# Attention block: score matmuls and the tiles of the maxima issued two by two instead of one by one

## The chip, the cores and the metric

The kernel runs on one core of one Trainium2 chip. The metric is the device time of one execution in microseconds (us). Of the engines, PE (TensorE) does matmuls, PEld is its weight load, DVE is VectorE, ACT is ScalarE, POOL is GpSimd, and SP issues the DMAs.

## What is computed

Cross-attention with 16 heads of 32, then a gated feed-forward layer, on x of shape 8 x 1024 x 512 and a context of the same shape:

```python
q, k, v = split(layernorm(x) @ Wq.T), split(ctx @ Wk.T), split(ctx @ Wv.T)
scores = where(mask, q @ k.T / sqrt(32), -inf)
x = x + (softmax(scores) @ v) @ Wo.T
xn = layernorm(x); x_prev = xn shifted by one row
xr, xk = mu_r * xn + (1 - mu_r) * x_prev, mu_k * xn + (1 - mu_k) * x_prev
out = x + sigmoid(xr @ W_r.T) * (square(relu(xk @ W_k.T)) @ W_v.T)
```

The change touches the attention stage alone: `softmax(scores) @ v`.

## The kernel before

There are three stages, `project` (q, k, v), `attend` (attention and the product with Wo) and `finish` (feed-forward). `attend` works on 32 groups of four heads, each in two halves of 512 queries, so on NH = 64 halves, called n.

A half has U = 32 units u, each one head (u % 4) by 128 keys (u // 4). For one unit PE computes the scores of 128 keys by 512 queries in one matmul (L742, `unit`) into one of RING = 3 PSUM banks `score`, and ACT turns them into probabilities with Exp (L873). The rows of q and k are stacked with low halves, a mask row and two rows that hold the row maximum of each query, so that the maximum is already taken off when Exp reads the score.

The maxima have to be known one half ahead. So PE also computes the same scores for half n + 1 in the other layout (128 queries by 512 keys, 32 tiles per half; L57 in `tile_of_scores`, called by `fill`) into one of MRING = 4 banks `m_bank` (the trace calls them v), and DVE reduces each tile to its maximum (L887, `take`). When the 32 tiles of a half are done, one transpose on PE (L789, one more fill, called a turn) brings the maxima into rows, DVE splits them in two, and SP stores them into the stack. A half thus has 33 fills in most cases.

PE's order is written out by hand in its program. For every u it issues one score, then the fills that `fills_at(n, u)` deals to that u (mostly one; two at the last unit of a half). After u = 3, 11, 19 and 27 comes a gather (L754, probabilities times v for eight units, 32 matmuls in tiles of 32 columns), after u = 19 also the sums of the probabilities (L769). This splits a half into four stretches of eight scores, which are named here by their units: A is 4 to 11, B is 12 to 19, C is 20 to 27 (the turn stands in it, at u = 23), and D is 28 to 31 with 0 to 3 of the next half (nine tiles of maxima).

Three waits tie PE to ACT and DVE inside a stretch. They hang on the weight load of a matmul, and PE takes its instructions in their order. A score waits until Exp has read the score three before it:

```python
if place(n, u) >= RING:
    pe.wait_ge(read_out, place(n, u) - (RING - 1))
```

A fill waits until DVE has taken the fill four before it (`m_free`, L778). A gather waits for Exp of the last unit of its own eight, which lies four units back (L751). POOL adds up probabilities beside all that (L839, L844).

In half n = 62 the transposes of Wo follow four of the units (`WO_BEHIND`).

Of the kernel before, what the change touches and what calls it, by code (L numbers as in the profile page):

```python
# [54 lines left out]
def tile_of_scores(nc, bank, q_stack, k_stack, t, k):  # L55
    h, qt, j = k // (TT * NB), k // NB % TT, k % NB
    return nc.tensor.matmul(bank[:], q_stack[0:STACK, t % 2, h, qt * P:(qt + 1) * P],  # L57
                            k_stack[0:STACK, h, j * BLK:(j + 1) * BLK], start=True, stop=True)
# [16 lines left out]
def products(nc, out, stat, mov, between=None):  # L75

    n = 0
    for c in range(C):
        for s, m in ((1, 0), (0, 1), (0, 0)):
            last = nc.tensor.matmul(out, stat(s, c), mov(m, c), start=n == 0, stop=n == 3 * C - 1)  # L80
            n += 1
            if between and n % 4 == 0 and n < 3 * C:
                between(n // 4 - 1)
    return last
# [440 lines left out]
def attend(nc, q_half, k_half, v_rows, mask_rows, inverse_rows, ident, attended, weights, nat, loaded, q_first, k_first,  # L525
# [12 lines left out]
    with ExitStack() as ctx:  # L538
# [6 lines left out]
        U = KC * HG  # L545
# [12 lines left out]
        RAW_AT = GATHER_AT - 1  # L558
        INVERT = 6
        LAST_TURN = 13  # L560
        WO_BEHIND = (16, 20, 24, 28)
        W = BLK // DH

        q_stack = [q_first, sb("q_stack", [P, NB, HG, BLK], F32R)]
# [46 lines left out]
        def place(n, u):  # L611

            return n * U + max(n - 1, 0) + u + (n > 0 and u >= BEFORE_SUMS)

        def sums_place(n):
            return place(n + 1, BEFORE_SUMS) - 1 if n + 1 < NH else place(n, U - 1) + 1
# [5 lines left out]
        def made(e):  # L622
            return e + 1 - FIRST

        def added(n):

            return ADDED if n < NH - 2 else ADDED - 1 - (n + 2 - NH)

        def adds_before(n):
            return min(n, NH - 2) * A + sum(STEPS * (added(t) - 1) for t in range(NH - 2, n))  # L630

        def fills_at(n, u):
            span = begin[n + 1] - begin[n]
            if n == NH - 2:
                if u == LAST_TURN:
                    return range(len(fills) - 1, len(fills))
                return range(begin[n] + u, begin[n] + u + 1) if u < span - 1 else range(0)
            return range(begin[n] + u * span // U, begin[n] + (u + 1) * span // U)
# [95 lines left out]
        @block.tensor  # L734
        def _(pe):
            def unit(n, u):
                p, h, kc = n // 2 % 2, u % HG, u // HG
                if u == 0 and n > 0:
                    pe.wait_ge(max_set, n * 32)
                if place(n, u) >= RING:  # L740
                    pe.wait_ge(read_out, place(n, u) - (RING - 1))
                nc.tensor.matmul(score[place(n, u) % RING][:], k_stack[p][0:STACK + 2, h, kc * P:(kc + 1) * P],  # L742
                                 q_stack[p][0:STACK + 2, n % 2, h, :], start=True, stop=True).then_inc(scored, 1)

            def gather(n, step):
                p = n // 2 % 2
                if step == 0:
                    pe.wait_ge(v_loaded[p], n // 4 * 16 + 16)
                    if n > 0:
                        pe.wait_ge(raw_made, n)  # L750
                pe.wait_ge(read_out, place(n, (step + 1) * PER - 1) + 1)  # L751
                for kc in range(CHUNKS * step, CHUNKS * (step + 1)):
                    for h in range(HG):
                        last = nc.tensor.matmul(out_bank[h * DH:(h + 1) * DH, :], v_in[p][:, kc, h * DH:(h + 1) * DH],  # L754
                                                prob[kc][:, h, :], tile_position=(0, h * DH),
                                                start=kc == 0, stop=kc == KC - 1)
                last.then_inc(gathered, 1)

            def make_sums(n, first=0, stop=None):

                bank = score[sums_place(n) % RING]
                parts = [acc[n % 2]] + prob[added(n):]
                if first == 0:
                    pe.wait_ge(pool_added, adds_before(n + 1))
                    pe.wait_ge(read_out, sums_place(n) - (RING - 1))
                for k, part in list(enumerate(parts))[first:stop]:
                    at = PARTLY if k == 1 and n < NH - 2 else 0
                    for h in range(HG):
                        last = nc.tensor.matmul(bank[h * DH:(h + 1) * DH, at:BLK], ones_block[:], part[:, h, at:BLK],  # L769
                                                start=k == 0, stop=k == len(parts) - 1, tile_position=(0, h * DH))  # L770
                if stop is None:
                    last.then_inc(scored, 1)

            def fill(e):
                kind, t, k = fills[e]
                bank, p = m_bank[e % MRING], t // 2 % 2
                if e - FIRST >= MRING:
                    pe.wait_ge(m_free, made(e) - MRING)  # L778
                if kind == "tile":
                    if k == 0 and t == 2:  # L780
                        pe.wait_ge(ones_set, 32)
                    if k == 0 and t > 1:
                        pe.wait_ge(q_loaded[p][t % 2], (t // 4 + p) * 48)
                    if k % (TT * NB) == 0 and t % 2 == 0:
                        pe.wait_ge(k_loaded[p][k // (TT * NB)], (t // 4 + p) * 64)
                    last = tile_of_scores(nc, bank, q_stack[p], k_stack[p], t, k)
                else:
                    pe.wait_ge(neg_made, t)
                    last = nc.tensor.transpose(bank[0:COLS, 0:P], neg_max[:], ident[:])  # L789
                last.then_inc(m_filled, 1)  # L790

            def turn_wo(c):
                if c == 0:
                    pe.wait_ge(loaded[0], 16)
                    pe.wait_ge(m_free, made(len(fills) - 1))
                for o in range(C):
                    last = nc.tensor.transpose(m_bank[c][:, o * P:(o + 1) * P], nat[0][:, o, c * P:(c + 1) * P], ident[:])
                last.then_inc(wo_turned, 1)

            pe.wait_ge(block_made, 1)  # L800
            for n in range(NH):
                for u in range(U):
                    unit(n, u)
                    for e in fills_at(n, u):
                        fill(e)
                    if u % PER == GATHER_AT - 1:
                        if u >= PER:
                            gather(n, u // PER - 1)
                        elif n > 0:
                            gather(n - 1, BLOCKS - 1)  # L810
                    if u == BEFORE_SUMS - 1 and n > 0:
                        make_sums(n - 1)
                    if n == NH - 2 and u in WO_BEHIND:
                        turn_wo(WO_BEHIND.index(u))
            singles = KC - added(NH - 1)
            make_sums(NH - 1, 0, singles)
            gather(NH - 1, BLOCKS - 1)
            make_sums(NH - 1, singles)
            pe.wait_ge(wo_low, C)
            pe.wait_ge(a_low, G)  # L820
            for tt in range(TT):
                products(nc, v_bank[tt][:], lambda s, c: a_half[s][:, c, tt * P:(tt + 1) * P],
                         lambda s, c: wo[s][:, c, :]).then_inc(o_done, 1)
# [623 lines left out]
```

## Time and profile before

| | us |
|---|---|
| median of 3 runs (lowest, highest) | 3071.38 (3070.5, 3071.43) |
| the profiled execution | 3070.95 |
| its span, first to last instruction | 3069.2 |
| `project` and the first maxima, up to the first score | 624 |
| `attend` up to its last scores | 1668 |
| the rest of `attend`, and `finish` | 777 |

| engine | busy us | share of the span |
|---|---|---|
| PE | 3012.7 | 98% |
| DVE | 2151.0 | 70% |
| POOL | 1747.0 | 57% |
| ACT | 1508.9 | 49% |

Busy time of PE is the time in which at least one matmul is in flight; a matmul of 512 columns has a record of about 0.40 us, but the next one starts about 0.23 us after it. So a busy PE says little of waits of a tenth of a microsecond. These are read from the start times in the timeline and from the starts of the weight loads.

### The profile page before, as it was taken

The page shows a single profiled execution, that of the slowest core. Times are in us where ns is not written, and L with a number is a line of the kernel's source. Part 1 is how long each engine was busy: PE and PEld are TensorE (multiplying, and loading weights), DVE is VectorE, ACT ScalarE, POOL GpSimd, SP SyncE. Part 2 cuts the span into 40 slices and gives each one's busy share as a digit, 9 for nine tenths or more (in the row PEclk, how much of TensorE's full clock was granted, in tenths as well). Part 3 has the DMA queues.
Part 4 walks back from the last instruction along what each step waited for, and adds up shares of the span by engine and source line. Part 5 has one row for each costly group of instructions (what it writes and reads, how often), then busy time and mean ns, then how long its engine had stood idle before and what let it go on. Part 6 is the DMA issues. An engine that isn't in the chain of part 4 may idle for free. (4 is left out here: it accounts for less than half of the span.)

```text
span 3069.2 us, 45726 instructions
## 1 busy us (share of the span) xinstructions
PE 3012.7 (98%) x16072; PEld 2001.7 (65%) x16072; DVE 2151.0 (70%) x3808; ACT 1508.9 (49%) x2857; POOL 1747.0 (57%) x769
## 2 busy tenths in 40 slices
PE   8999999989999999999999999999996999999999
PEld 6888888845555555555555555555545888888887
DVE  5544445677777777777777777787735776776775
ACT  3222222156666666666666666666653333333332
POOL 0000001069999999999999999999962122122120
PEclk9999999989999999999999999999998999999999
DMA  6555555553232323232323232323212223323221
GB/s 221 208 204 195 213 194 197 173 148 90 73 93 72 95 68 95 69 98 71 98 71 98 71 99 71 99 71 95 64 53 83 94 71 109 96 68 109 96 68 55
DMA packets 209879, 331.10 MB, mean 108 GB/s; under 512 B 40058, under 2 KB 74898, under 8 KB 209714
## 3 DMA queue, kind: packets, MB, share of 16 engines
q1 hardware_dynamic: 209716, 329.01, 35.4%
q8 instruction: 92, 1.51, 0.2%
q14 instruction: 71, 0.58, 0.1%
HBM read 209.20 MB, written 118.10 MB: 107 GB/s over the span
## 5 line engine op out<-in xcount | busy, mean ns | idle before, releaser
L887 DVE TENSOR_REDUCE part_max<-v 128x1 f32<-128x512 f32 x2002 | 1230.8, 678 | 358.5 <-PE v L57 358.5
L839 POOL TENSOR_TENSOR b_acc<-b_acc,b_prob 128x1024 f32<-128x1024 f32 x506 | 1189.2, 2391 | 0.0
L873 ACT ACTIVATE b_prob<-b_score 128x512 f32<-128x512 f32 x2048 | 1038.7, 624 | 261.5 <-PE b_score L742 255.4
L754 PE MATMUL b_out<-b_prob,b_v_in 128*32 128x512 f32 x4096 | 494.8, 601 | 0.0
L742 PE MATMUL b_score<-q_first,k_first 99*128 99x512 f32 x1024 | 422.3, 416 | 7.8 <-DMA q_first<-max_half 6.6
L742 PE MATMUL b_score<-b_q_stack,b_k_stack 99*128 99x512 f32 x1024 | 421.0, 417 | 1.4 <-ACT b_prob L873 1.3
L57 PE MATMUL v<-b_k_stack,b_q_stack 97*128 97x512 f32 x1024 | 405.5, 402 | 0.1
L57 PE MATMUL v<-k_first,q_first 97*128 97x512 f32 x978 | 387.8, 402 | 0.0
L839 POOL TENSOR_TENSOR b_acc<-b_prob 128x1024 f32<-128x1024 f32 x128 | 302.8, 2386 | 83.4 <-ACT b_prob L873 77.6
L742 PEld LDWEIGHTS b_score<-q_first,k_first 99*128 99x128 f32 x1024 | 194.2, 190 | 179.8 <-issue 106.5
L742 PEld LDWEIGHTS b_score<-b_q_stack,b_k_stack 99*128 99x128 f32 x1024 | 192.2, 188 | 181.0 <-issue 105.3
L358 POOL TENSOR_TENSOR a_rstd<-a_variance,a_power 128x4 f32<-128x4 f32 x14 | 14.2, 1011 | 456.0 <-DVE a_variance L426 456.0
L754 PEld LDWEIGHTS b_out<-b_prob,b_v_in 128*32 128x32 f32 x4096 | 107.3, 109 | 237.2 <-issue 177.4
L57 PEld LDWEIGHTS v<-b_k_stack,b_q_stack 97*128 97x128 f32 x1024 | 194.8, 190 | 43.9 <-DVE part_max L887 18.8
L57 PEld LDWEIGHTS v<-k_first,q_first 97*128 97x128 f32 x978 | 186.3, 191 | 39.8 <-DVE part_max L887 16.0
L1081 POOL TENSOR_TENSOR pair<-whole,pair 128x2048 fp32r<-128x2048 f32 x15 | 69.2, 4610 | 223.9 <-ACT pair L1173 212.2
L80 PE MATMUL v<-a_w,a_cT 128*128 128x512 f32 x768 | 184.4, 394 | 0.0
L80 PE MATMUL c_a<-c_xk,c_w 128*128 128x512 f32 x768 | 177.0, 389 | 2.2 <-issue 2.2
L80 PE MATMUL v<-c_w,c_kact 128*128 128x512 f32 x768 | 178.4, 391 | 0.0
L80 PE MATMUL c_a<-c_w,c_xr 128*128 128x512 f32 x768 | 177.4, 390 | 0.0
L80 PE MATMUL v<-q_first,pair 128*128 128x512 f32 x768 | 177.0, 389 | 0.0
L1085 POOL TENSOR_TENSOR c_rstd<-c_variance,c_power 128x4 f32<-128x4 f32 x16 | 16.1, 1008 | 276.2 <-DVE c_variance L1277 276.2
(140 smaller groups left out, 3538.7 us busy)
## 6 DMA issues: line engine op xcount, KB each, us to landing
q_half<-a_q_out SPq DMA_DIRECT2D x32, 1024.0 KB, 6.1
k_half<-pair SPq DMA_DIRECT2D x32, 1024.0 KB, 5.4
q_first<-q_half SPq DMA_DIRECT2D x96, 256.0 KB, 4.7
k_first<-k_half SPq DMA_DIRECT2D x192, 128.0 KB
b_q_stack<-q_half SPq DMA_DIRECT2D x96, 256.0 KB, 4.5
b_k_stack<-k_half SPq DMA_DIRECT2D x192, 128.0 KB
x_first<-in_x_dram SPq DMA_DIRECT2D x16, 1024.0 KB, 7.5
a_c_in<-in_ctx_dram SPq DMA_DIRECT2D x16, 1024.0 KB, 5.4
```

Source lines behind the costliest of these rows:

```text
L57: return nc.tensor.matmul(bank[:], q_stack[0:STACK, t % 2, h, qt * P:(qt + 1) * P], k_stack[0:STACK, h, j * BLK:(j + 1) * BLK], start=True ...
L80: last = nc.tensor.matmul(out, stat(s, c), mov(m, c), start=n == 0, stop=n == 3 * C - 1)
L358: nc.gpsimd.tensor_tensor(rstd[:], variance[:], power[:], ALU.pow).then_inc(rstd_made, 1)
L742: nc.tensor.matmul(score[place(n, u) % RING][:], k_stack[p][0:STACK + 2, h, kc * P:(kc + 1) * P], q_stack[p][0:STACK + 2, n % 2, h, :], st ...
L754: last = nc.tensor.matmul(out_bank[h * DH:(h + 1) * DH, :], v_in[p][:, kc, h * DH:(h + 1) * DH], prob[kc][:, h, :], tile_position=(0, h * DH),
L839: nc.gpsimd.tensor_tensor(total[:, heads, :], prob[0][:, heads, :] if kc == 1 else total[:, heads, :], prob[kc][:, heads, :], ALU.add).the ...
L873: nc.scalar.activation(prob[kc][:, h, :], score[place(n, u) % RING][:], ACT.Exp).then_inc(read_out, 1)
L887: nc.vector.tensor_reduce(part_max[t % 2][:, col, j:j + 1], bank[:], mybir.AxisListType.X, ALU.max).then_inc(m_free, 1)
L1081: nc.gpsimd.tensor_tensor(a_half[1][:], a_in[:], a_half[0][:].bitcast(F32), ALU.subtract).then_inc(a_low, 1)
L1085: nc.gpsimd.tensor_tensor(rstd[:], variance[:], power[:], ALU.pow).then_inc(rstd_made, 1)
```

## The change

In the loop over the units PE now takes two units at a time: score u - 1, score u, then the fills of u - 1 and those of u. Gathers, sums and the rest stand behind odd units already and stay there. `WO_BEHIND` moves by one because only odd units are now met. The number of instructions, the banks and the waits of each instruction stay as they were. The programs of ACT, DVE, POOL and SP are the same.

```diff
-        WO_BEHIND = (16, 20, 24, 28)
+        WO_BEHIND = (17, 21, 25, 29)
...
             for n in range(NH):
-                for u in range(U):
+                for u in range(1, U, 2):
+                    unit(n, u - 1)
                     unit(n, u)
-                    for e in fills_at(n, u):
-                        fill(e)
+                    for t in (u - 1, u):
+                        for e in fills_at(n, t):
+                            fill(e)
                     if u % PER == GATHER_AT - 1:
```

On PE, the end of a stretch B up to its gather; b_score rows are scores, v rows tiles of the maxima, b_out rows the gather. Before:

```order
L742 MATMUL b_score<-b_q_stack,b_k_stack 128x512 [waits b_read_out]
L57 MATMUL v<-b_k_stack,b_q_stack 128x512 [waits b_m_free]
L742 MATMUL b_score<-b_q_stack,b_k_stack 128x512 [waits b_read_out]
L57 MATMUL v<-k_first,q_first 128x512 [waits b_k_loaded0_0,b_q_loaded0_0,b_m_free]
L742 MATMUL b_score<-b_q_stack,b_k_stack 128x512 [waits b_read_out]
L57 MATMUL v<-k_first,q_first 128x512 [waits b_m_free]
L754 MATMUL b_out<-b_prob,b_v_in 32x512 [waits b_read_out]
```

And after, at the same place:

```order
L742 MATMUL b_score<-b_q_stack,b_k_stack 128x512 [waits b_read_out] x2
L57 MATMUL v<-b_k_stack,b_q_stack 128x512 [waits b_m_free] x2
L742 MATMUL b_score<-b_q_stack,b_k_stack 128x512 [waits b_read_out] x2
L57 MATMUL v<-k_first,q_first 128x512 [waits b_k_loaded0_0,b_q_loaded0_0,b_m_free]
L57 MATMUL v<-k_first,q_first 128x512 [waits b_m_free]
L754 MATMUL b_out<-b_prob,b_v_in 32x512 [waits b_read_out]
```

Behind the last score of the stretch there now stand two tiles of the maxima and no longer one; the tile that stood ahead of that score has moved behind it.

On PE, the start of a stretch D, from the gather of C on. Before:

```order
L754 MATMUL b_out<-b_prob,b_v_in 32x512 x7
L742 MATMUL b_score<-b_q_stack,b_k_stack 128x512 [waits b_read_out]
L57 MATMUL v<-k_first,q_first 128x512 [waits b_m_free]
L742 MATMUL b_score<-b_q_stack,b_k_stack 128x512 [waits b_read_out]
L57 MATMUL v<-k_first,q_first 128x512 [waits b_m_free]
```

And after:

```order
L754 MATMUL b_out<-b_prob,b_v_in 32x512 x7
L742 MATMUL b_score<-b_q_stack,b_k_stack 128x512 [waits b_read_out] x2
L57 MATMUL v<-k_first,q_first 128x512 [waits b_m_free] x2
L742 MATMUL b_score<-b_q_stack,b_k_stack 128x512 [waits b_read_out] x2
L57 MATMUL v<-k_first,q_first 128x512 [waits b_m_free] x3
```

The first tile of the stretch moved from behind the first score to behind the second, as in every stretch, and the two tiles of the half's last unit now end a run of three.

## Rows read from the trace of the kernel before

**Rows 1.** The page: busy shares in 40 slices, and TensorE's granted clock.

```profile
PE   8999999989999999999999999999996999999999
...
DVE  5544445677777777777777777787735776776775
ACT  3222222156666666666666666666653333333332
...
PEclk9999999989999999999999999999998999999999
```

**Rows 2.** Windows: us, busy of each engine, PEclk; then the turns by tile.

```profile
624.00:2292.00 1668.00, 1659.87 (x9728) 884.77 (x9728) 1270.40 (x2269) 1099.47 (x2172) 1568.84 (x696) 0.99 0.31 85
...
1401.34:1427.23 25.89, 25.89 (x155) 13.90 (x153) 20.16 (x37) 17.19 (x35) 24.78 (x12) 1.00 0.43 125
...
  L789 PE MATMUL v<-ident,neg_max x63: 272/273/278, 641.2 to 2250.6; 128*16 128x128 f32 x63
```

**Rows 3.** Timeline, PE and its weight loads, stretch B: start us, length us.

```profile
1417.32 0.50 PE L742 MATMUL b_score<-b_q_stack,b_k_stack 99*128 99x512 f32 x1
1417.65 0.40 PE L57 MATMUL v<-b_k_stack,b_q_stack 97*128 97x512 f32 x1
...
1420.48 0.39 PE L57 MATMUL v<-k_first,q_first 97*128 97x512 f32 x1
1420.72 0.39 PE L742 MATMUL b_score<-b_q_stack,b_k_stack 99*128 99x512 f32 x1
1420.95 0.40 PE L57 MATMUL v<-k_first,q_first 97*128 97x512 f32 x1
1421.28 1.92 PE L754 MATMUL b_out<-b_prob,b_v_in 128*32 128x512 f32 x16
...
1420.54 0.19 PEld L742 LDWEIGHTS b_score<-b_q_stack,b_k_stack 99*128 99x128 f32 x1
```

**Rows 4.** Timeline, ACT: first Exp of stretch B alone, all eight, then stretch C.

```profile
1417.93 0.60 ACT L873 ACTIVATE b_prob<-b_score 128x512 f32<-128x512 f32 x1 [1.74 <-PE b_score L742]
...
1417.93 4.03 ACT L873 ACTIVATE b_prob<-b_score 128x512 f32<-128x512 f32 x8 [1.74 <-PE b_score L742]
...
1426.12 4.02 ACT L873 ACTIVATE b_prob<-b_score 128x512 f32<-128x512 f32 x8
```

**Rows 5.** Timeline, the end of stretch A: last weight load of a score, gather.

```profile
1414.77 0.19 PEld L742 LDWEIGHTS b_score<-b_q_stack,b_k_stack 99*128 99x128 f32 x1
...
1415.14 0.39 PE L57 MATMUL v<-b_k_stack,b_q_stack 97*128 97x512 f32 x1
1415.46 1.92 PE L754 MATMUL b_out<-b_prob,b_v_in 128*32 128x512 f32 x16
```

**Rows 6.** Timeline, the end of stretch C, in brackets the idle time and its releaser.

```profile
1428.72 0.19 PEld L742 LDWEIGHTS b_score<-b_q_stack,b_k_stack 99*128 99x128 f32 x1 [0.19 <-ACT b_prob L873]
...
1429.07 0.40 PE L57 MATMUL v<-k_first,q_first 97*128 97x512 f32 x1
1429.40 1.92 PE L754 MATMUL b_out<-b_prob,b_v_in 128*32 128x512 f32 x16
```

**Rows 7.** Timeline, stretch D: DVE, then PE and its weight load.

```profile
1406.12 5.47 DVE L887 TENSOR_REDUCE part_max<-v 128x1 f32<-128x512 f32 x9 [0.97 <-PE v L57]
...
1407.09 0.63 PE L57 MATMUL v<-b_k_stack,b_q_stack 97*128 97x512 f32 x2
1407.55 0.40 PE L742 MATMUL b_score<-b_q_stack,b_k_stack 99*128 99x512 f32 x1
...
1409.68 1.92 PE L754 MATMUL b_out<-b_prob,b_v_in 128*32 128x512 f32 x16
...
1409.26 0.19 PEld L57 LDWEIGHTS v<-b_k_stack,b_q_stack 97*128 97x128 f32 x1 [0.30 <-DVE part_max L887]
```

**Rows 8.** The chain that ended last: 48 products of the last stage.

```profile
2378.67 10.90 PE v L80 x48
```

## The prediction

> **What bounds the kernel now.** I began with the slices of the page: in the attention stage, slices 9 to 30, PE is at 9 almost throughout, DVE at 7, ACT at 6, and the granted clock at 9, which is the 2.4 GHz level [rows 1]. The chain that ended last lies in the last stage and says nothing about this change. The windows put the stage at 1668.0 us, and one half, from turn to turn, at 25.89; in it POOL is busy for 24.78, DVE 20.16, ACT 17.19 [rows 2]. PE is 25.89 of 25.89, but its records overlap, so that doesn't tell whether it waits. The timeline of one stretch does.
>
> In stretch B the matmuls follow each other every 0.235 us (1420.48, 1420.72, 1420.95) [rows 3]. A score with its tile of the maxima thus takes PE 0.47. Behind the gather, where no matmul hides its weight load, the first score is followed after 0.33 [rows 3]; a bare weight load costs 0.10. So a load that starts up to 0.235 - 0.10 = 0.13 behind the start of the matmul ahead of it costs nothing.
>
> ACT is a little slower than PE here. Eight Exps take 4.03 and the first alone 0.60, so one follows the other by (4.03 - 0.60) / 7 = 0.49, without a gap [rows 4]. The first starts at 1417.93, so the fifth ends at 1417.93 + 0.60 + 4 x 0.49 = 1420.49. The weight load of the eighth score, which needs just that Exp for its bank, starts at 1420.54 [rows 3], 0.05 behind it. It is 0.06 behind the start of the tile ahead of it (1420.48), so it is hidden. The order of before works on this margin: PE runs 0.02 ahead of ACT with each unit, three banks take that up, and the gather, some 1.9 us long, lets ACT and DVE catch up. At the end of a stretch the last score is released by ACT, and one tile follows it.
>
> In stretch C the turn is a short matmul, PE is ahead earlier, and the last score waits visibly: its load, released by Exp, starts at 1428.72, and the tile behind it at 1429.07, 0.35 later, which is 0.10 + 0.235 with 0.015 over [rows 6]. In stretch D there are nine tiles, DVE takes them in one row without a gap (nine in 5.47), and the load of the last tile is released by DVE at 1409.26 [rows 7]. So each stretch ends on a chain of ACT or of DVE that began with the first score or first tile behind the gather, and PE has no slack towards either.
>
> **The change part by part.** It adds and removes no instruction. In each pair the first unit's tile moves from ahead of the second score to behind it, and that score one place forward: 16 times in a half.
>
> The chain of Exp starts at the end of the first score behind the gather, which stays the first. Its later scores come earlier than before, but Exp is taken at its own 0.49, so the fifth Exp ends when it did, and the eighth score can't start sooner. Queued behind it on PE now stand two tiles and then the gather. The tile that used to run during the wait for ACT runs after it.
>
> In stretch B: the load of the last score at 1420.54 as before, bare now, since the matmul ahead is the seventh score, a pair's first, which is not held by this Exp: 1420.64. Then two tiles, 0.235 each, end PE's steps at 1421.11, and the gather starts 0.33 after the last tile's start (1420.95 to 1421.28 before) [rows 3], so the sum is 1420.54 + 0.10 + 0.235 + 0.235 + 0.33 = 1421.44 in place of 1421.28: 0.16 later. In stretch A: 1414.77 + 0.10 + 0.47 + 0.32 (1415.14 to 1415.46) = 1415.66 in place of 1415.46: 0.20 later [rows 5]. In stretch C the load was bare already, and one more tile lies behind it: 0.235 later [rows 6].
>
> In stretch D it is DVE. The first tile now stands behind the second score, 0.235 later, DVE takes nine in a row from there, so the release of the last tile and with it the gather move by 0.235 [rows 7]. ACT's chain is as long there as elsewhere, in a stretch with one more matmul, so DVE's is the later one.
>
> A half gains 0.16 + 0.20 + 0.235 + 0.235 = 0.83 us. Between the first and the last of the 63 turns, 641.2 and 2250.6, lie 62 halves [rows 2]: 62 x 0.83 = 51.5, and 0.4 for the stretches A and B of the first half. The last half has no tiles, so its scores already follow one another. Together 52.
>
> What costs nothing: WO_BEHIND moves the transposes of Wo by one unit (some 0.5 us) in one half, long before Wo is used, so nobody waits for them; if that cover is gone it is that 0.5 us, once. ACT stands idle 1.74 us ahead of a stretch [rows 4], which takes up a later start of the next one. POOL has 24.78 of work in a half that grows to 26.7, so it waits longer and holds nobody [rows 2]. The turn's store on SP is as late as the turn, and the half behind it too.
>
> Bounds. The bare load of 0.10 in A and B might be hidden in part: without it a half gains 0.63. Two of a kind might follow each other as the products of the last stage do, 10.90 / 48 = 0.227 [rows 8]; that takes 0.008 from two tiles in each of four stretches, 0.06, and leaves 0.57, or 35 us. I keep 0.235, since two tiles in a row took 0.46 together (1407.09 to 1407.55) [rows 7], and the bare 0.10, since the load behind a gather is the same load. Upward, DVE starts 0.235 later in every stretch, so it may hold the end of A and B too, which makes 0.235 in each and 0.94 in all; and one more second score of a pair per half may lay its load bare ahead of a chain, 0.10: 1.04, or 65 us. The range is 3106 to 3136.
>
> One rule of the Trainium skill would make the sum larger. The page "ScalarE: Activation LUTs", section "What ACT_TABLE_LOAD costs", gives an activation 186 ns and 0.833 ns an element, with about 93 ns of it overlapped by the next; by that an Exp of 512 would follow after an estimated 0.52 us. The fifth would end 0.12 later, A and B would cost 0.12 more each, and the 62 halves some 15 us more. The trace has 0.49, which decides.
>
> **The rivals.** First, no change: the wait is hidden, or doesn't depend on the order. If no weight load were ever hidden, 16 matmuls of a stretch would take 16 x 0.335 = 5.4 us whatever their order, more than eight Exps (4.03 [rows 4]); ACT and DVE would then hold nobody, and the time would be 3071. The pitch of 0.235 with a load and 0.33 where it is bare speak against it [rows 3]. This is what a rule of the Trainium skill would give: "TensorE: Matmul & The Clock Gate", Part 3, section "The mechanism", says that a weight load overlaps running matmuls only where their row groups differ, and scores of 99 rows and tiles of 97 share them all; the rows of this trace disagree with it. 5 in 100.
>
> Second, faster: like behind like runs at the 0.227 of the products [rows 8], where score and tile in turn take 0.235. With 65 matmuls in a half that is 0.5 us, 32 us in all, and 3039. It decides from the point where no stretch ends on a wait for ACT or DVE. The releasers in C and D name ACT and DVE [rows 6, 7], and two like tiles took 0.23 each [rows 7]. 5 in 100.
>
> Third, slower by less: ACT isn't at its floor but follows PE, and goes faster where two scores lie ready. If Exp followed by 0.44, the fifth would end 0.2 earlier, A to C would cost almost nothing, and D alone would pay: 62 x 0.235 = 15 us, 3086. But ACT has no gap within eight, and the load of the last score waits for it, which a follower would not bring about [rows 3, 4]. 7 in 100.
>
> That the change doesn't do what it says is excluded by the order of PE shown above.
>
> **How the numbers follow.** The sum is made against the profiled execution, 3070.95 with a span of 3069.2; 3070.95 + 52 = 3123, and the median of 3071.38 is so near that I leave it there. My forecast has 83 in 100, the rivals 5, 5 and 7. About 0.2%, 6 us, is what a measurement of this kernel can tell from no change. Slower by more: 83 + 7 = 90; within: 5; faster: 5. The range 3106 to 3136 leaves out the three rivals, 17 in 100.
>
> **What would show it.** In the profile after, a half from turn to turn should be 26.7 in place of 25.89. The load of the last score of a stretch should still start 0.05 behind the end of the fifth Exp, with the gather 0.90 behind that load (0.10 + 0.47 + 0.33) in A to C. In D the last tile should be released by DVE, with its first reduce 0.235 later behind the gather. Exp in a row should still follow by 0.49, ACT's idle time ahead of a stretch should grow by the 0.2, and the other two stages should take what they took. I am wrong if the gather follows the load after 0.67 as in B before, if Exp follows faster than 0.49, or if like matmuls follow after 0.227.

## The result, and the profile after

The changed kernel takes 3122.40 us (median of 4 runs, 3121.5 to 3123.13) against 3070.95 (3070.5 to 3071.43): 1.0166 times as long, 95% interval 1.0154 to 1.0178. The profiled execution took 3123.13, its span 3121.2 in place of 3069.2. All but 0.4 of it is in the attention stage. Windows of the profile after (us, busy of PE, PEld, DVE, ACT and POOL, granted clock, DMA), the stage and one half from turn to turn, and the turns by tile:

```profile
624.00:2344.00 1720.00, 1711.86 (x9729) 850.77 (x9729) 1269.43 (x2266) 1101.02 (x2173) 1569.08 (x696) 1.00 0.31 82
1426.35:1453.15 26.80, 26.80 (x155) 13.35 (x153) 20.16 (x37) 17.23 (x35) 24.82 (x12) 1.00 0.44 120
...
  L789 PE MATMUL v<-ident,neg_max x63: 272/273/277, 641.4 to 2304.0; 128*16 128x128 f32 x63
```

The stage has 52 us more with the same work on DVE, ACT and POOL, and this half has 26.80 where it had 25.89 [rows 2]; the mean over the 62 halves between the turns is 26.82, before 25.96. POOL works 24.82 in it, before 24.78, and only waits longer. The granted clock is 1.00 in both halves, the 2.4 GHz level.

The end of a stretch B, PE and its weight loads, timeline of the kernel after (start us, length us, in brackets idle time and its releaser):

```profile
1442.94 0.73 PE L742 MATMUL b_score<-b_q_stack,b_k_stack 99*128 99x512 f32 x2
1443.51 0.63 PE L57 MATMUL v<-b_k_stack,b_q_stack 97*128 97x512 f32 x2
...
1445.03 0.66 PE L742 MATMUL b_score<-b_q_stack,b_k_stack 99*128 99x512 f32 x2
...
1446.00 0.69 PE L742 MATMUL b_score<-b_q_stack,b_k_stack 99*128 99x512 f32 x2
1446.52 0.63 PE L57 MATMUL v<-k_first,q_first 97*128 97x512 f32 x2
1447.09 1.92 PE L754 MATMUL b_out<-b_prob,b_v_in 128*32 128x512 f32 x16
...
1445.77 0.19 PEld L742 LDWEIGHTS b_score<-b_q_stack,b_k_stack 99*128 99x128 f32 x1
1446.19 0.19 PEld L742 LDWEIGHTS b_score<-b_q_stack,b_k_stack 99*128 99x128 f32 x1 [0.23 <-ACT b_prob L875]
1446.30 0.42 PEld L57 LDWEIGHTS v<-k_first,q_first 97*128 97x128 f32 x2
```

And ACT's Exps in that stretch:

```profile
1443.56 4.05 ACT L875 ACTIVATE b_prob<-b_score 128x512 f32<-128x512 f32 x8 [1.96 <-POOL b_acc L841]
```

The last score's load starts at 1446.19, released by ACT. The one ahead of it started at 1445.77 with the pair's first score at 1446.00, so this load is bare (not hidden behind a matmul): the next load follows 0.11 later, and the two tiles and the gather come after it. The first Exp starts 0.62 behind the first score (1442.94 to 1443.56), in [rows 3, 4] 0.61, and the eight follow at (4.05 - 0.60) / 7 = 0.49, as in [rows 4]. The fifth Exp ends at 1446.14, by its own record, and the load follows 0.05 behind. From that load to the gather it is 1447.09 - 1446.19 = 0.90, where [rows 3] have 1421.28 - 1420.54 = 0.74. (POOL's name in the brackets is of no weight: the Exp starts 0.12 behind the end of its score, as it did when PE was named.) ACT's idle time ahead of the stretch grew from 1.74 to 1.96.

The chain of Exp stands nearly as it stood, but not to the last hundredth. The fifth score, the first of a pair, starts 1445.03 - 1442.94 = 2.09 behind the first one; before it was 1419.30 - 1417.32 = 1.98:

```profile
1419.30 0.40 PE L742 MATMUL b_score<-b_q_stack,b_k_stack 99*128 99x512 f32 x1
```

The fifth Exp has to wait for it. As the median over the 59 halves of the table below, that Exp ends 0.02 later behind the first score than before in A and in B, and no later in C.

Stretch D, DVE, then PE and its loads:

```profile
1431.50 5.47 DVE L889 TENSOR_REDUCE part_max<-v 128x1 f32<-128x512 f32 x9 [1.22 <-PE v L57]
```

```profile
1430.49 0.73 PE L742 MATMUL b_score<-q_first,k_first 99*128 99x512 f32 x2
1431.06 0.62 PE L57 MATMUL v<-b_k_stack,b_q_stack 97*128 97x512 f32 x2
...
1435.07 1.92 PE L754 MATMUL b_out<-b_prob,b_v_in 128*32 128x512 f32 x16
...
1434.63 0.19 PEld L57 LDWEIGHTS v<-b_k_stack,b_q_stack 97*128 97x128 f32 x1 [0.40 <-DVE part_max L889]
```

DVE takes its nine in 5.47 as in [rows 7], and from its first reduce (1431.50) to the gather (1435.07) it is 3.57, in [rows 7] 1409.68 - 1406.12 = 3.56. What grew is DVE's idle time ahead, from 0.97 to 1.22.

All four stretches of both kernels, and of the experiments below, are in one table. A stretch is measured from the start of its first score to that of the next stretch, as the mean over 59 halves, worked out from the start times of the score rows in each trace. The time is the median of each kernel's runs.

| kernel | A | B | C | D | median us |
|---|---|---|---|---|---|
| before | 5.80 | 8.22 | 5.76 | 6.19 | 3070.95 |
| after | 6.01 | 8.42 | 5.99 | 6.43 | 3122.40 |
| e1, only the last pair of a stretch | 5.99 | 8.37 | 5.99 | 6.20 | 3109.21 |
| e2, only the first pair of a stretch | 5.93 | 8.28 | 5.76 | 6.42 | 3097.43 |
| e3, one by one, Exp of 384 | 5.80 | 8.22 | 5.68 | 6.19 | 3060.77 |
| e4, two by two, Exp of 384 | 5.94 | 8.28 | 5.74 | 6.42 | 3091.28 |
| e5, one by one, reduces of 384 | 5.80 | 8.18 | 5.76 | 6.04 | 3061.44 |
| e6, two by two, reduces of 384 | 6.01 | 8.39 | 5.98 | 6.20 | 3107.88 |
| e7, one by one, both of 384 | 5.79 | 8.17 | 5.68 | 6.03 | 3050.51 |
| e8, two by two, both of 384 | 5.79 | 8.18 | 5.71 | 6.04 | 3050.11 |
| e9, one by one, ninth tile in C | 5.80 | 8.22 | 6.05 | 5.86 | 3068.89 |
| e10, two by two, ninth tile in C | 6.01 | 8.42 | 6.28 | 6.05 | 3116.81 |
| e11, one by one, tile first in D | 5.80 | 8.22 | 6.10 | 5.78 | 3068.12 |

The kernel before had 3070.91 (e1 to e4), 3071.31 (e5 to e8), 3070.22 (e9, e10) and 3071.34 (e11) on the chips of the experiments.

### The profile page after: what moved, and what is told of

Same layout as the page of the kernel before. It is cut to its first block and busy times, and to the rows that moved or that the text cites. A ratio compares the mean times of both kernels' runs of the same rounds, so it can differ in the third digit from the quotient of the medians.

```text
span 3121.2 us, 45726 instructions
## 1 busy us (share of the span) xinstructions
PE 3063.9 (98%) x16072; PEld 1967.4 (63%) x16072; DVE 2151.6 (69%) x3808; ACT 1510.4 (48%) x2857; POOL 1747.4 (56%) x769
## 5 line engine op out<-in xcount | busy, mean ns | idle before, releaser
L742 PE MATMUL b_score<-q_first,k_first 99*128 99x512 f32 x1024 | 366.6, 437 | 7.8 <-DMA q_first<-max_half 6.5
L742 PE MATMUL b_score<-b_q_stack,b_k_stack 99*128 99x512 f32 x1024 | 369.3, 437 | 1.4 <-ACT b_prob L875 1.1
L57 PE MATMUL v<-b_k_stack,b_q_stack 97*128 97x512 f32 x1024 | 333.9, 403 | 0.2 <-DVE part_max L889 0.2
L742 PEld LDWEIGHTS b_score<-q_first,k_first 99*128 99x128 f32 x1024 | 183.2, 189 | 217.1 <-issue 106.5
L742 PEld LDWEIGHTS b_score<-b_q_stack,b_k_stack 99*128 99x128 f32 x1024 | 182.0, 187 | 216.0 <-issue 103.5
L57 PE MATMUL v<-k_first,q_first 97*128 97x512 f32 x978 | 316.6, 401 | 0.0
```

## The experiments

The theory: in A, B and C the last score of a stretch is released by ACT at a time that the order doesn't change, and one tile more stands behind it; in D the row of DVE starts one matmul later. The rival that the result alone doesn't exclude: pairs cost on PE itself, each its share. Edits of kernels issued two by two are shown against the changed kernel, the others against the kernel before.

**Which pairs cost (e1, e2).** In e1 only the last pair of a stretch is issued two by two, in e2 only the first; the other pairs keep the order of before.

```diff
                     unit(n, u - 1)
+                    paired = u % PER == GATHER_AT - 1
+                    if not paired:
+                        for e in fills_at(n, u - 1):
+                            fill(e)
                     unit(n, u)
-                    for t in (u - 1, u):
+                    for t in (u - 1, u) if paired else (u,):
```

In e2 the condition is `u % PER == GATHER_AT + 1`.

> Only the last pair of each stretch is issued two by two (units 10 and 11, 18 and 19, 26 and 27, 2 and 3); the other twelve pairs of a half stand as before the change. My theory (the last score of a stretch is released by ACT, and one tile more stands behind it; DVE's start decides in D): A +0.2, B +0.2, C +0.23, D 0 against before, 0.63 a half, 3110 us. Rival (every pair costs its own share of the 0.87 us that a half gained, through its bare weight load or its neighbour of the same kind): 0.05 in every stretch, 0.22 a half, 3084 us.

> Only the first pair of each stretch is issued two by two (units 4 and 5, 12 and 13, 20 and 21, 28 and 29). My theory: the second score of that pair has a free bank, and six single units behind it take up what it moved, so A, B and C stay as before (within 0.03); in D the first tile comes 0.235 later to DVE, which takes nine in a row, so D +0.235; 62 x 0.235 = 15 us, 3086 us, all of it in D. Rival (every pair costs its own share): 0.05 in every stretch, also about 3084 us, but D +0.05 and A, B and C +0.05 each. Rival (DVE's later start costs nothing): 3071 us.

e1 took 3109.21 us, 1.0124 of before (1.0107 to 1.0141): A +0.19, B +0.15, C +0.23, D +0.01. One pair in four costs 0.57 of the 0.63 that four cost in A to C, and next to nothing in D. Shares per pair are out. The end of its stretch B reads as in the full change, with the load of the last score released by ACT and two tiles behind it, 0.89 from that load to the gather:

```profile
1439.77 0.19 PEld L742 LDWEIGHTS b_score<-b_q_stack,b_k_stack 99*128 99x128 f32 x1 [0.30 <-ACT b_prob L879]
...
1440.66 1.92 PE L754 MATMUL b_out<-b_prob,b_v_in 128*32 128x512 f32 x16
```

e2 took 3097.43, 1.0093 (1.0076 to 1.011), 11 us above what I expected. C is +0.00 and D +0.23, as the theory has it. But A is +0.13 and B +0.06. The last tile of stretch D, and then that of A, in e2:

```profile
1421.56 0.19 PEld L57 LDWEIGHTS v<-b_k_stack,b_q_stack 97*128 97x128 f32 x1 [0.30 <-DVE part_max L893]
...
1427.51 0.19 PEld L57 LDWEIGHTS v<-b_k_stack,b_q_stack 97*128 97x128 f32 x1 [0.24 <-DVE part_max L893]
```

In A too the last tile is released by DVE (in 57 of the 59 halves), whose chain started later there as well, behind the first pair. DVE has a reciprocal among the eight reduces of A:

```profile
1424.86 1.89 DVE L893 TENSOR_REDUCE part_max<-v 128x1 f32<-128x512 f32 x3 [0.96 <-PE v L57]
1426.66 0.24 DVE L912 RECIPROCAL b_inverse<-b_sums_in 128x16 f32<-128x16 f32 x1
1426.82 3.01 DVE L893 TENSOR_REDUCE part_max<-v 128x1 f32<-128x512 f32 x5
```

So in A there are two chains, DVE's at +0.13 and ACT's at +0.2, and the later one counts. In the full change the earlier can't be seen: there the load of A's last tile names DVE in none of the 59 halves.

**ACT's part and DVE's part (e3 to e8).** Exp on 384 of the 512 columns of a score (from the second half on; the other probabilities keep old values), the reduces on 384 of the 512 columns of a tile (the maxima leave out a quarter of the keys), and both, each in the order of before and in that of the change.

```diff
-                    nc.scalar.activation(prob[kc][:, h, :], score[place(n, u) % RING][:], ACT.Exp).then_inc(read_out, 1)
+                    width = BLK if n == 0 else 3 * P
+                    nc.scalar.activation(prob[kc][:, h, 0:width], score[place(n, u) % RING][:, 0:width], ACT.Exp
+                                         ).then_inc(read_out, 1)
...
-                    nc.vector.tensor_reduce(part_max[t % 2][:, col, j:j + 1], bank[:], mybir.AxisListType.X, ALU.max
+                    nc.vector.tensor_reduce(part_max[t % 2][:, col, j:j + 1], bank[:, 0:3 * P], mybir.AxisListType.X, ALU.max
```

> Order of before. From the second half on Exp takes 384 of the 512 columns of a score (the other probabilities keep the first half's values), so one Exp should follow the other by some 0.37 to 0.39 us in place of 0.49. My theory: A, B and D are paced by PE or DVE and stay; C loses the wait for ACT of its last scores, 0.07 to 0.1 a half; 3065 us. Rival (ACT paces every stretch): all four get shorter by a tenth of a us or more, under 3050 us.

> Order of the change, and Exp on 384 of the 512 columns from the second half on as in the run ahead. My theory: without ACT's wait B costs nothing any more, C at most 0.12, A at most 0.18 (there DVE also has a reciprocal to do) and D still 0.235, against the run ahead with the same Exp: 0.25 to 0.5 a half, 15 to 31 us, 3080 to 3096 us. Rival (the order costs on PE itself): the whole 0.87 a half, 52 us above the run ahead.

> Order of before. DVE reduces 384 of the 512 columns of each tile (the maxima leave a quarter of the keys out), so one reduce should follow the other by some 0.46 us in place of 0.60. My theory: only D is held by DVE, so D gets shorter by 0.1 to 0.2 a half and the rest stays; 6 to 12 us, 3059 to 3065 us. Rival (DVE holds other stretches too): A or B get shorter as well.

> Order of the change, and reduces of 384 columns as in the run ahead. My theory: A, B and C are held by ACT and keep their +0.2, +0.2 and +0.23 against the run ahead; D is no longer held by DVE but then by ACT, and keeps 0.1 to 0.2: 0.73 to 0.83 a half, 45 to 51 us above the run ahead. Rival (DVE's later start is the cost in all stretches): little over the run ahead, under 20 us.

> Order of before, both Exp (from the second half on) and the reduces on 384 of 512 columns. My theory: the gains of C and D add up, 0.2 to 0.3 a half, 3052 to 3059 us, and PE alone paces the stretches.

> Order of the change, both Exp and the reduces on 384 of 512 columns. My theory: with neither ACT nor DVE waited for the order costs next to nothing, 0 to 0.12 a half, 0 to 8 us above the run ahead. Rival (the order costs on PE itself, by bare weight loads or by matmuls of one kind behind each other): 40 us or more above it. Rival (like behind like is faster on PE): below it by up to 0.06 a half for each stretch.

One by one, a faster ACT shortens C alone, by 0.08 (e3), and a faster DVE mostly D, by 0.15 (e5); A stays at 5.79 or 5.80 in both and in e7. That is the order of before: PE sets A and nearly B, ACT holds C a little, DVE D. e3 fell by 10 us where I expected 6. In the profiled executions 1.2 us of it lie in half 62 and 3.6 in the last half, 22.95 in place of 26.54, which has scores alone and so goes at ACT's pace; of the 3.6, 1.7 are the clock of one gather in the kernel before, told below, and not the edit. The two gains add up: 10.1 and 9.9 us, and 20.8 with both (e7), a little more than I had expected.

Two by two against one by one: 51.5 us with nothing cut, 3091.28 - 3060.77 = 30.5 with the faster Exp (e4 against e3), 3107.88 - 3061.44 = 46.4 with the faster reduces (e6 against e5), and 3050.11 - 3050.51 = -0.4 with both (e8 against e7). With Exp cut, A +0.14, B +0.06 and D +0.23 are left, nearly the numbers of e2, and C +0.05, which e2 didn't have; the load of the last tile names DVE in at least 57 of the 59 halves in each of the four stretches, so these are DVE's. With the reduces cut, A to C keep +0.21 to +0.22, and D keeps 0.16, where no last tile names DVE any more and the last score is released by ACT. With both cut no stretch costs over 0.03. The order is free on PE to within that; what it costs are the waits for the two engines.

The end of the same stretch B in e8:

```profile
1411.30 0.63 PE L742 MATMUL b_score<-b_q_stack,b_k_stack 99*128 99x512 f32 x2
1411.76 0.63 PE L57 MATMUL v<-b_k_stack,b_q_stack 97*128 97x512 f32 x2
1412.23 0.64 PE L742 MATMUL b_score<-b_q_stack,b_k_stack 99*128 99x512 f32 x2
1412.71 0.63 PE L57 MATMUL v<-k_first,q_first 97*128 97x512 f32 x2
1413.27 1.92 PE L754 MATMUL b_out<-b_prob,b_v_in 128*32 128x512 f32 x16
...
1412.36 0.19 PEld L742 LDWEIGHTS b_score<-b_q_stack,b_k_stack 99*128 99x128 f32 x1 [0.17 <-ACT b_prob L876]
```

Two like matmuls take 0.46 or 0.47 (1411.30, 1411.76, 1412.23), as a score and a tile in turn do in [rows 3]: no gain from like behind like. The last score's load still names ACT, 0.13 behind the start of the pair's first score at 1412.23, and the gather starts 3.96 behind the first score (1409.31 to 1413.27), as in [rows 3], 1417.32 to 1421.28: a load that was late by 0.13 cost nothing here.

**Attempts at a faster order (e9 to e11).** In e9 and e10 the second fill of one unit moves from unit 31 to unit 23, beside the turn, so that D has eight tiles; in e11 the first tile of D stands ahead of its first score.

```diff
-            return range(begin[n] + u * span // U, begin[n] + (u + 1) * span // U)
+            def dealt(v):
+                return begin[n + 1] if v == U else begin[n] + (v * span + (8 if v and span == U + 1 else 0)) // U
+
+            return range(dealt(u), dealt(u + 1))
```

```diff
-                    unit(n, u)
+                    if u != U - 4:
+                        unit(n, u)
                     for e in fills_at(n, u):
                         fill(e)
+                    if u == U - 4:
+                        unit(n, u)
```

> Order of before, score and tile one by one, but in the halves with 33 fills the second fill of one unit stands at unit 23, beside the short turn, and no longer at unit 31. D then has eight tiles and C eight and the turn. My theory (D is held by DVE's nine in a row, C by ACT with some 0.2 us of PE to spare): D falls from 6.19 to A's 5.80, C rises from 5.76 to 5.83 to 5.95: 0.2 to 0.3 us less in each of 51 halves, 10 to 16 us, 3055 to 3061 us, faster than both kernels. Rival (a tile costs its 0.235 wherever it stands): 3071 us.

> The same place of the extra fill in the order of the change. My theory: D with eight tiles is held by ACT as A is and falls from 6.42 to 6.00; C with eight tiles and the turn rises by 0.2 to 0.25; net 0.15 to 0.25 less in each of 51 halves, 3109 to 3115 us. Two by two still costs 0.7 to 0.9 a half against one by one with the same dealing: 45 to 57 us above the run ahead.

> Order of before, but in D the first tile stands ahead of the first score behind the gather, where it stood behind it; nothing else moves. It turns the change's D around: DVE's row of nine starts 0.235 earlier. My theory (DVE's start sets the end of D, with ACT some 0.2 us behind it): the last tile's weight load is no longer bare, D falls by 0.08 to 0.12, from 6.19 to about 6.08; 62 x 0.1 = 6 us, 3064 to 3066 us. Rival (ACT's later start, 0.235, takes over): D rises by up to 0.15, 3071 to 3080 us.

e9 took 3068.89, 0.9996 of before (0.9987 to 1.0005): no difference, where I expected 10 to 16 us less. D fell nearly as expected, but C rose by 0.29. I had left out what the turn is on DVE. It is short on PE but takes DVE 0.51 (1400.83 to 1401.34), nearly as long as a tile; in C of e9, where the last tile's load is released by DVE:

```profile
1400.83 0.27 DVE L895 CAST max_half<-v 16x128 fp32r<-16x128 f32 x1
1401.14 0.28 DVE L897 TENSOR_TENSOR max_half<-v,max_half 16x128 fp32r<-16x128 f32 x1
1401.34 3.06 DVE L890 TENSOR_REDUCE part_max<-v 128x1 f32<-128x512 f32 x5
```

```profile
1402.07 0.19 PEld L57 LDWEIGHTS v<-b_k_stack,b_q_stack 97*128 97x128 f32 x1 [0.30 <-DVE part_max L890]
```

So the stretch of nine for DVE went from D to C. e10 has the same shift, C +0.29 and D -0.38 against after, at 3116.81, a little more than expected; it stands 47.9 us above e9, so two by two costs nearly the same with either dealing.

e11 turns D around. It took 3068.12, 0.9988 (0.9979 to 0.9997), 3.2 us less than before on its chip, a tenth of a per cent, just clear of no change; the expectation was 5 to 7. Its interval overlaps that of e9, so it isn't shown to be faster than e9. In the table its first score of D comes one tile later, so C and D count together: 11.95 before, 11.87 now, -0.07. DVE's idle time ahead of its nine shrank to 0.73, and the last tile isn't held any more. The rows show a wait of a score in its place:

```profile
1404.29 5.57 DVE L890 TENSOR_REDUCE part_max<-v 128x1 f32<-128x512 f32 x9 [0.73 <-PE v L57]
```

```profile
1405.23 0.19 PEld L742 LDWEIGHTS b_score<-q_first,k_first 99*128 99x128 f32 x1 [0.25 <-ACT b_prob L876]
...
1407.52 0.19 PEld L57 LDWEIGHTS v<-b_k_stack,b_q_stack 97*128 97x128 f32 x1
```

## Why the prediction was right, and where its steps were off

The time, 3123 against 3122.40, and the sign were right, and the mechanism is the one that was named. That the sum came within a microsecond is in part luck, as the terms show.

The chain of Exp: it stayed where it was to 0.02 us (first Exp 0.62 behind the first score, 0.49 each), and the load of the last score waits for the fifth and starts 0.05 behind it, as forecast. One sentence of that step was too simple: "Its later scores come earlier than before" holds for the second score of each pair, but the fifth score comes 0.1 later, and its Exp with it by 0.02 in A and B. The distance from that load to the gather, forecast as 0.90, is 0.90 in A, B and C (medians over the 59 halves). e4 and e8 show that ACT is the cause: with a faster Exp B costs 0.06 in place of 0.20, and with both engines faster nothing. The 0.49 itself was measured again; the estimate of 0.52 worked out from the Trainium skill ("ScalarE: Activation LUTs", section "What ACT_TABLE_LOAD costs") stays above the trace.

The start of DVE in D: forecast 0.235, measured 0.24 (6.43 - 6.19), with DVE's nine as long as before and its idle time 0.25 longer. e2 shows it alone: only the first pair of D is two by two, and D has the whole 0.23.

The terms: A 0.20 forecast and 0.21 measured, C 0.235 and 0.23, D 0.235 and 0.24. B was mis-sized: "1421.44 in place of 1421.28: 0.16 later" was 0.20. The half of [rows 3] has 0.74 from the load to the gather, while the median before is 0.72 and after 0.90, so this part is 0.18; the other 0.02 is the later fifth Exp. So a half gained 0.87 in place of 0.83; from the first turn to the last that is (2304.0 - 641.4) - (2250.6 - 641.2) = 53.2 us in place of 51.5. The stretches ahead of the first turn gained 0.2 where I had 0.4.

The whole still came to 52, since the time behind the last turn shrank by 1.4, and that is luck. In the profiled execution of the kernel before, the last gather of the last half ran at a granted clock of 0.52, the 1.2 GHz level, and took 3.52 to the next score (2287.25 to 2290.77); ahead of it PE had been busy for 7.14 of 7.20 us at 1.00. In the kernel after, the same gather had 1.00 and took 1.85 (2340.46 to 2342.31). In e11, whose last half is issued as in the kernel before, it had 1.00 as well and took 1.86. What made the clock fall there is not shown.

One step described the end of A too simply. DVE's chain was given only as a bound ("it may hold the end of A and B too"), and the chain of ACT as the one that holds. Both hold: ACT's at +0.2, DVE's 0.07 ahead of it. It made no difference to the sum, but it did to e2. D is the same the other way round: DVE's chain is the later one, but without it D still costs 0.16 (e6), by ACT's.

The rivals. That weight loads never hide falls with the 0.47 per two matmuls in all these traces, and e8 shows loads hidden under matmuls of the same rows. One sentence of the Trainium skill says this of matmuls in the same row groups ("TensorE: Matmul & The Clock Gate", Part 3, section "The mechanism"); another there also lets a load into the background weight buffer go ahead of running matmuls, and the 0.47 disagrees with the first alone. That like runs faster behind like falls with e8. That ACT would follow a pair faster falls with the 0.49.

## What to carry to other kernels

Where two engines read what PE makes, by way of rings of a few banks, the order on PE decides which consumer starts first and what PE has left to do when it must wait. To put a producer's matmul earlier than its bank comes free turns the work that used to cover the wait into work behind it. Before regrouping, look at the last matmul ahead of the next fixed point (here the gather): who releases it, by what margin, and how much stands behind it.

A stretch can have two chains that end within a tenth of a microsecond. Taking one away shows the other and not the end of the cost; vary both, alone and together, to see what each is worth.

## What was not expected

A turn costs PE 0.03 us of its time (the next matmul starts 0.03 behind it, 1400.00 to 1400.03 in e9) but DVE 0.51, a cast and a subtraction of 16 x 128 with records of 0.27 and 0.28, against 0.60 for a tile. Where DVE holds a stretch, it counts nearly as a tile (e9).

In the changed kernel the second score of the first pair has its load 0.11 behind the load of the first, bare as that one is, so the first tile's reduce starts 1.0 us behind the first score's start (1430.49 to 1431.50).
